# A Mamba, cross-attention and mixture-of-experts layer on one core: the experts' steps planned in two parts, with 16 result buffers and three parts added on TensorE at the end

### Which function is being tuned?

```python
logits = -dist2(x, keys) + x @ rw.T + rb
topv, topi = jax.lax.top_k(logits, 4)
w = jax.nn.softmax(topv, axis=-1)
hidden = gelu(x @ w1[e].T + b1[e])      # 128 -> 512, for each chosen e
exp_out = hidden @ w2[e].T + b2[e]      # 512 -> 128
fused = sum over the four chosen e of w * exp_out
x = layernorm(x + fused)
```

### Which lines change?

1. **Early plan.** TensorE counts the rows of the first six groups (`early_counts`, at lag 3, so in the iteration after the last group's mixer) and VectorE plans 16 full steps from them in 18 operations (`early_plan`, in its order right behind the last group's `neg_max`). SP, TensorE and ScalarE wait only for `plan` at 18 before they begin. SP loads the first eight blocks, writes all 16 pads (each 128 rows now, not 256), and loads the next eight.
2. **Later plan.** The count of all rows (`all_counts`) is issued by TensorE after its first two `up` parts. VectorE does three pieces of the later plan (pads, blocks, pairs) ahead of its first step and eight more behind steps 0 to 7, one each. From step 16 on, all users wait for `plan` at 57. The 56 later steps are four units of 14, with mixed steps at places 6 and 13.
3. **Buffers.** The ring of rows has eight places, in memory that the mixer has left by then, and a place comes free after the `up` of the step eight before. Weights and destinations have a ring of 28 of their own. There are 16 result buffers; the sends of four steps share one of four semaphores. The PSUM banks are dealt out anew: `up` has 0 to 3, `down` 4 and 5, and 6 and 7 stay with the routing and the end.
4. **End.** TensorE adds three of the four parts, VectorE only x2, one part and TensorE's sum. There are three buffers for the sum.

The core of the diff; the memory layout, renamed operands and removed lines of the old plan and loads are cut:

```diff
+EARLY = 16
+EARLY_GROUPS = 6
+LATER = PAIRS - EARLY
+UNIT_AT = (0, 8, 16, 30, 44, 58)
+MIXED_AT = (6, 13)
...
-ROWS_RING, Y_RING, HID_RING = 9, 6, 3
-PART_BUFS = 4
+ROWS_RING, WD_RING, Y_RING, HID_RING = 8, 28, 16, 3
+BATCH = 4
+BATCH_SEMS = Y_RING // BATCH
+PART_BUFS, TOTALS = 4, 3
...
+EARLY_PLANNED, PADS_PLANNED, N_PLAN = 18, 21, 57
...
+            ("v", 1), ("z0", 0), ("seg0", 0), ("seg1", 0), ("x1_T", 1), ("ranks", 2), ("early_counts", 3), ("z1", 0), ("q", 1),
...
+            ("z_gate1", 0), ("neg_max", 1), ("early_plan", 3), ("cb_masked", 0), ("mix0", 0), ("xdt", 0), ("mix1", 0),
...
+        def mixed_no(j):
+
+            u, b = divmod(j - EARLY, UNIT_AT[3] - UNIT_AT[2])
+            return len(MIXED_AT) * u + MIXED_AT.index(b) if j >= EARLY and b in MIXED_AT else None
+
         def two_experts(j):
-            return j % STEPS_UNIT == STEPS_UNIT - 1
+            return mixed_no(j) is not None
...
+        def parts_sem(j):
+
+            return sem(f"parts_sent{j // BATCH % BATCH_SEMS}")
+
         def parts_landed(j):
 
-            return 16 * HALVES * (j // Y_RING + 1)
+            return 16 * HALVES * BATCH * (j // BATCH // BATCH_SEMS + 1)
...
+                eng.dma_start(rows_dram[bass.ds(at[e], P), :], pad_rows[:, 0, :]).then_inc(sem("padded"), 16)
...
+            for p in range(2):
+                sp.wait_ge(sem(f"rows_sent{p}"), 16 * GT * TOPK * EARLY_GROUPS // 2 + 16)
+            sp.wait_ge(sem("plan"), EARLY_PLANNED)
+
+            def load_block(j, cols, at):
+
+                r, n = j % ROWS_RING, len(range(STEP)[cols])
+                halves = rows_dram[bass.ds(at, n), 0:D].bitcast(F16).rearrange("r (a d) -> r a d", a=2)
+                sp.dma_start(xgT[r][:, :, cols], halves, transpose=True).then_inc(sem(f"xg_loaded{r}"), 16)
+                sp.dma_start(row_wd[j % WD_RING][:, cols.start // P:cols.stop // P, :],
+                             rows_dram[bass.ds(at, n), W_COL:ROW_W].rearrange("(i p) w -> p i w", p=P)
+                             ).then_inc(sem(f"xg_loaded{r}"), 16)
+
+            def load_unit(first):
+                pair, n, single, k = unit_entries(first)
+                rows_at = of_unit(first, read_plan(step_row, pair, n, SPE, E * REGION),
+                                  read_plan(step_row, single, k, SPE, E * REGION) if k else [])
+                ex = read_unit(first, SPE)
+                for j in range(first, first + len(rows_at)):
+                    if j == ROWS_RING // 2:
+                        sp.wait_ge(sem("w_low"), 2 * E)
+                    if j >= ROWS_RING:
+                        sp.wait_ge(sem("up"), 2 * (j - ROWS_RING) + 2)
+                    if j >= WD_RING:
+                        sp.wait_ge(parts_sem(j - WD_RING), parts_landed(j - WD_RING))
+                    width = STEP // len(rows_at[j - first])
+                    for h, at in enumerate(rows_at[j - first]):
+                        load_block(j, slice(h * width, (h + 1) * width), at)
+                    m = j + 3
+                    if m < STEPS and two_experts(m):
+                        for e, place in zip(ex[m - first], staged_at(m)):
+                            sp.dma_start(place, w_all[:, bass.ds(e, 1), :].rearrange("p e w -> p (e w)")
+                                         ).then_inc(sem(f"w_staged{mixed_no(m) % 2}"), 16)
+
+            load_unit(UNIT_AT[0])
             pad_experts(sp, SPE, 0)
+            pad_experts(sp, SPE, E // 2)
+            load_unit(UNIT_AT[1])
+
             sp.wait_ge(sem("padded"), 16 * E)
             for p in range(2):
                 sp.wait_ge(sem(f"rows_sent{p}"), 16 * GT * TOPK * GROUPS // 2 + 16)
             sp.wait_ge(sem("plan"), N_PLAN)
...
+            for first in UNIT_AT[2:]:
+                load_unit(first)
...
+            for j in range(STEPS - BATCH * BATCH_SEMS, STEPS, BATCH):
+                sp.wait_ge(parts_sem(j), parts_landed(j))
             for f in range(GROUPS):
                 if f >= PART_BUFS:
-                    sp.wait_ge(sem("sum"), 3 * (f - PART_BUFS + 1))
+                    sp.wait_ge(sem("sum"), 2 * (f - PART_BUFS + 1))
...
-                    dst = row_wd[j % ROWS_RING][:, h, 1:2].bitcast(U32)
+                    dst = row_wd[j % WD_RING][:, h, 1:2].bitcast(U32)
...
-                                            ).then_inc(sem(f"parts_sent{j % Y_RING}"), 16)
+                                            ).then_inc(parts_sem(j), 16)
...
-            pad_experts(act, ACTE, E // 2)
-            act.wait_ge(sem("plan"), N_PLAN)
+            act.wait_ge(sem("plan"), EARLY_PLANNED)
...
+                if j == EARLY:
+                    act.wait_ge(sem("plan"), N_PLAN)
...
+            def early_plan(c, p):
+
+                if not isinstance(c, int) or c != EARLY_GROUPS - 1:
+                    return
+                scratch = onehot[0:1, :, :]
+                dve.wait_ge(sem("counts"), 1)
+                planned(v.tensor_copy(cnt[:, :], banks[0][0:1, 0:E]))
+                planned(v.memset(early_upto, 0.0))
+                planned(v.memset(taken_early, 0.0))
+                full = multiples[:, HALVES::HALVES]
+                n = MULTIPLES // HALVES - 1
+                planned(v.tensor_tensor(scratch[:, :, 0:n], cnt[:, :].unsqueeze(2).to_broadcast([1, E, n]),
+                                        full.unsqueeze(1).to_broadcast([1, E, n]), ALU.is_gt))
+                planned(v.tensor_reduce(n_early, scratch[:, :, 0:n], AX_X, ALU.add))
+                summed_upto(early_upto[:, 1:E + 1], n_early, scratch)
+                planned(v.tensor_scalar(early_upto, early_upto, float(EARLY), None, ALU.min))
+                planned(v.tensor_tensor(taken_early[:, 0:E], early_upto[:, 1:E + 1], early_upto[:, 0:E], ALU.subtract))
+                planned(v.tensor_scalar(per_early, taken_early[:, 0:E], -float(STEP), float(REGION),
+                                        ALU.mult, ALU.add))
+                planned(v.tensor_tensor(scratch, early_upto[:, 1:E + 1].unsqueeze(1).to_broadcast([1, EARLY, E]),
+                                        step_no[:, 0:EARLY].unsqueeze(2).to_broadcast([1, EARLY, E]), ALU.is_le))
+                planned(v.tensor_reduce(step_ef[:, 0:EARLY], scratch, AX_X, ALU.add))
+                planned(v.tensor_tensor(scratch, scratch, per_early.unsqueeze(1).to_broadcast([1, EARLY, E]), ALU.mult))
+                planned(v.tensor_reduce(row_f[:, 0:EARLY], scratch, AX_X, ALU.add))
+                planned(v.scalar_tensor_tensor(row_f[:, 0:EARLY], step_no[:, 0:EARLY], float(STEP),
+                                               row_f[:, 0:EARLY], ALU.mult, ALU.add))
+                planned(v.tensor_scalar(step_row[:, 0:EARLY], row_f[:, 0:EARLY], float(E * REGION), None, ALU.min))
+                plan_words(0, EARLY // WORD, words[:, 0:EARLY // WORD, :])
+                assert n_plan[0] == EARLY_PLANNED
...
+            def plan_pads():
+                dve.wait_ge(sem("counts"), 2)
+                planned(v.tensor_copy(cnt[:, :], late[0][0:1, 0:E]))
+                planned(v.tensor_tensor(pad_f[:, :], cnt[:, :], region_of[0:1, :], ALU.add))
+                planned(v.tensor_copy(pad_at[:, :], pad_f[:, :]))
+                assert n_plan[0] == PADS_PLANNED
+
+            def plan_blocks():
+                planned(v.scalar_tensor_tensor(left, taken_early[:, 0:E], -float(STEP), cnt[:, :], ALU.mult, ALU.add))
+                planned(v.tensor_tensor(over, left.unsqueeze(2).to_broadcast([1, E, MULTIPLES]),
+                                        multiples[:, :].unsqueeze(1).to_broadcast([1, E, MULTIPLES]), ALU.is_gt))
+                planned(v.tensor_reduce(n_blocks, over, AX_X, ALU.add))
+
+            def plan_pairs():
+                second = over.rearrange("p e (m two) -> p e m two", two=HALVES)[:, :, :, 1]
+                planned(v.tensor_reduce(n_pairs, second, AX_X, ALU.add))
+                planned(v.memset(pairs_upto, 0.0))
+                planned(v.memset(n_taken, 0.0))
+
+            def plan_taken():
+                summed_upto(pairs_upto[:, 1:E + 1], n_pairs, before_e)
+                planned(v.tensor_scalar(pairs_upto, pairs_upto, float(LATER), None, ALU.min))
+                planned(v.tensor_tensor(n_taken[:, 0:E], pairs_upto[:, 1:E + 1], pairs_upto[:, 0:E], ALU.subtract))
...
+            def plan_gone():
+                planned(v.tensor_tensor(gone, n_taken, taken_early, ALU.add))
...
+            def plan_per():
+                planned(v.tensor_scalar(per_pair, n_taken[:, 0:E], -float(STEP), float(REGION), ALU.mult, ALU.add))
...
+            def plan_base():
+                planned(v.tensor_scalar(first_rows[:, 0:1], taken_early[:, 0:1], float(STEP), None, ALU.mult))
...
+            def plan_steps(d, first, n, last, per):
                 planned(v.tensor_tensor(d, last.unsqueeze(1).to_broadcast([1, n, E]),
                                         step_no[:, 0:n].unsqueeze(2).to_broadcast([1, n, E]), ALU.is_le))
```

(76 more changed lines are left out.)

196 lines of the change are left out of this document (77 added, 119 removed), and 2 rows, old and new, of tables (DVE_ORDER, PE_ORDER).

### What did one profiled run look like?

The page is one execution under the profiler, slowest core; times in us unless marked ns, Lnnn a source line. Parts: engine busy times, 40 slices in busy tenths (PEclk is TensorE's granted clock), DMA queues, the critical chain, the costliest instruction groups (busy, mean ns, idle before and its releaser), DMA issues. The chain is left out here.

```text
span 615.1 us, 15159 instructions
## 1 busy us (share of the span) xinstructions
PE 484.1 (79%) x4459; PEld 419.6 (68%) x4459; DVE 434.1 (71%) x1131; ACT 367.2 (60%) x857; POOL 385.5 (63%) x406
## 2 busy tenths in 40 slices
PE   3588998989898989897520399999999999995651
PEld 3568797968776777776310288899999998994210
DVE  1657799998999989887367066667666676674475
ACT  0345677676758576665430278678778786873134
POOL 6023234878878787877777147677777776777122
PEclk9999998989899989998555599999999999998786
DMA  7020212232314141413129356474665746654972
GB/s 275 18 75 1 63 64 72 88 110 86 112 40 154 43 151 35 127 37 120 49 91 185 81 117 156 97 156 115 135 156 92 158 92 154 146 116 143 345 270 69
DMA packets 99944, 70.63 MB, mean 115 GB/s; under 512 B 71770, under 2 KB 84706, under 8 KB 98721
## 3 DMA queue, kind: packets, MB, share of 16 engines
q1 hardware_dynamic: 83410, 47.02, 29.2%
q0 software_dynamic: 8768, 17.07, 10.3%
q10 hardware_dynamic: 7696, 5.66, 3.3%
HBM read 28.49 MB, written 24.41 MB: 86 GB/s over the span
## 5 line engine op out<-in xcount | busy, mean ns | idle before, releaser
L649 POOL DMA_INDIRECT parts_dram<-arena x144 | 156.1, 1084 | 69.4 <-issue 40.4
L631 POOL DMA_INDIRECT rows_dram<-rows,pos x128 | 134.1, 1047 | 46.5 <-issue 34.5
L850 ACT ACTIVATE arena<-bank,b_s 128x256 f32<-128x256 f32 (+1 forms) x320 | 124.1, 446 | 38.2 <-PE bank L1356 32.4
L1615 PE MATMUL bank<-w_all,arena 128*128 x512 | 98.0, 220 | 0.9 <-DVE arena L1281 0.9
L1616 PE MATMUL bank<-w_all,arena 128*128 x512 | 97.4, 220 | 0.0
L1354 PE MATMUL bank<-arena,w_all 128*128 128x256 f16 x256 | 70.9, 277 | 33.5 <-DMA arena<-rows_dram 32.0
L1617 PE MATMUL bank<-w_all,arena 128*128 x512 | 97.1, 219 | 0.0
L1290 DVE TENSOR_TENSOR arena<-bank,arena 128x256 f32<-128x256 f32 x72 | 30.6, 424 | 66.9 <-PE bank L1617 60.9
L1355 PE MATMUL bank<-arena,w_all 128*128 128x256 f16 x256 | 70.8, 277 | 0.0
L1356 PE MATMUL bank<-arena,w_all 128*128 128x256 f16 x256 | 70.7, 276 | 0.0
L1273 DVE TENSOR_TENSOR arena<-arena 128x512 f16<-128x512 f32 x72 | 49.2, 684 | 18.3 <-ACT arena L858 18.3
(11 more groups left out here) (247 smaller groups left out, 1373.4 us busy)
## 6 DMA issues: line engine op xcount, KB each, us to landing
rows<-w_all SPq DMA_DIRECT2D x16, 512.0 KB
arena<-parts_dram SPq DMA_DIRECT2D x8, 1024.0 KB, 7.4
w_stage<-in_w1T_dram SPq DMA_DIRECT2D x16, 256.0 KB, 3.9
w_stage<-in_w2T_dram SPq DMA_DIRECT2D x16, 256.0 KB, 2.7
parts_dram<-arena POOLq DMA_INDIRECT x144
arena<-in_xT_dram SPq DMA_DIRECT2D x4, 512.0 KB, 6.6
xT_g<-in_xT_dram SPq DMA_DIRECT2D x8, 256.0 KB, 3.4
arena<-in_x_dram SPq DMA_DIRECT2D x8, 256.0 KB, 3.0
```

What stands on the lines that cost most here:

```text
L631: pool.indirect_dma_start(rows_dram, bass.IndirectOffsetOnAxis(ap=pos[p][:, n:n + 1], axis=0), rows[p][:, t, k, :], None).then_inc(sem(f"r ...
L649: pool.indirect_dma_start(parts_dram, bass.IndirectOffsetOnAxis(ap=dst, axis=0), y_s[j % Y_RING][:, h, :], None, bounds_check=limit, oob_i ...
L850: ins = act.activation(hid[p][:, f, n * width:(n + 1) * width], banks[2 + 2 * p + f // 2][:, at:at + width], ACT.Gelu, bias=b1_s[:, bass.d ...
L1615: mm(ps, hd[:, f, 1, rows_of_h], w2[:, f, 0, :], start=(f == 0), stop=False)
```

### What were the times without the change?

| | us |
|---|---|
| median of 3 runs (lowest to highest) | 616.2 (615.97 to 617.08) |
| the profiled execution: time, and span of its profile | 616.91, 615.1 |
| TensorE, VectorE, ScalarE, POOL busy | 484.1, 434.1, 367.2, 385.5 |

### Faster or slower?

Run time went down by 4.8%.

The changed kernel takes **587.1 us** (median of 4 runs, 585.82 to 591.01) against 616.6 (4 runs, 615.97 to 620.45) of the kernel before on the same chip: a ratio of 0.952 (95% interval 0.946 to 0.958). The forecast was 589, in a range from 581 to 602. The profiled execution took 586.79, with a span of 585.1.

The account below looks back on a forecast made before the run. Three limits: POOL's row sends at the hand-over, TensorE with POOL nearly as full in the expert steps, and a 4.10 us cycle at the end. Gains of 21.5 + 5.5 = 27.0 took 616.91 to 589.9, median 589; range 581 to 602.

Parts of the forecast that it names:

- First product: Hand-over from mixer to experts: TensorE's first expert product starts at 320.6 in place of 348.77, 28.2 us earlier.
- the two ends given: SyncE's 16 pads of 128 rows: each costs between half of 0.9 us and all of it.
- Second count: First step: VectorE waits for the count of all rows, ready 7.9 us after the start, before 4.55: 3.4 back.
- Pieces of the plan: Steps 0 to 7: eight pieces of the later plan exceed VectorE's 0.80 us free per step, 5.1 back.
- Ring and buffers: Expert steps: block places come free earlier, so waits for rows of 3.6 us may go; half taken, 1.8 gained.
- TensorE's side at 546.2: End of the expert steps: TensorE's side, 21.5 us earlier, puts the end of the last send at 546.2.
- POOL's floor at 542.6: End of the expert steps: POOL begins results by 343.9, and 72 steps of 2.76 us end at 542.6.
- 3.6 behind: Expert steps: POOL is next to be late, only 3.6 us behind being the limit itself.
- the rival that was priced at 600: POOL sets the end: both sends of a step take 1.48 us, ending at 557; time 600, chance 0.13.
- End: Adding up and normalising eight groups: cycle falls from 4.10 to about 3.2 us, first sum later; net 5.5 gained.
- The crawl: Early expert steps: VectorE's pieces leave TensorE breaks and it falls to the lower clock; 597 to 605, chance 0.08.
- The rule weighed in the prediction: VectorE and GpSimd lock a shared port for whole instructions; a cast could wait a whole send, up to 2.94 us VectorE work per step.

Follow-up runs that it names:

- the run that undoes it: Changed kernel, but SyncE loads the first 16 steps only when the rows of all eight groups have landed, not six: 615.1 us.
- the balanced run: Changed kernel with TensorE's count of all rows ahead of the first up part and the later plan's pieces balanced over steps 0 to 7: 585.4 us.

### Why the prediction came out as it did

**The sum.** The span fell by 30.0, where 27.0 was forecast. The mixer's 2.2 of that is luck, as nothing was forecast there; without it 27.8 is left, in which the steps lost 2.3 less than forecast, and the end, the sends behind the last result and the first product gave 1.6 less together.

**First product.** 28.2 predicted, 27.9 found, and 27.5 by the run that undoes it. The early plan costs the last group 0.47 (its residual comes 6.30 behind the maximum, before 5.83), where 0.5 was said. The pads took 0.68 each (10.95 / 16), between the two ends given, and no step waited for the ninth block.

**Second count.** 3.4 predicted; VectorE's first hidden values come 7.27 behind the start in place of 7.9, so 2.7. The run with the count first gives the same 2.7 back there, and 1.8 behind the maximum, as its first product is 0.9 later. One trace doesn't settle the size: in the seven other runs that keep this order the values come 7.1 to 8.2 behind the start.

**Pieces of the plan.** This term, 5.1, was mis-sized. The pieces did about what was said where they stand: the results of steps 5, 6 and 7 come 3.0, 0.9 and 0.5 more than 2.76 behind the one ahead, against 3.0, 1.0 and 0.3. But the sum of count and pieces was 8.5, and 6.2 was found (5.4 when the same kernel ran again). The step that failed is the comparison with a clean stretch: the steps before had losses of their own between the results of steps 0 and 8, in VectorE's timeline of the kernel before:

```profile
356.69 0.42 DVE L1290 TENSOR_TENSOR arena<-bank,arena 128x256 f32<-128x256 f32 x1 [0.17 <-PE bank L1617]
361.22 0.42 DVE L1290 TENSOR_TENSOR arena<-bank,arena 128x256 f32<-128x256 f32 x1 [2.57 <-PE bank L1617]
...
381.37 0.42 DVE L1290 TENSOR_TENSOR arena<-bank,arena 128x256 f32<-128x256 f32 x1 [0.80 <-PE bank L1617]
```

Eight steps of 2.76 are 22.1, and these took 24.7: 2.6 lost (1.8 of it at the second result, 4.53 behind the first, and 0.7 at one unit's read). The new ones lose 5.5 there in all. The difference, 2.9, and the later first result, 3.3, make the 6.2.

**Ring and buffers.** 1.8 predicted, 1.9 found, but the half that was taken came out by luck. All of the waits for rows are gone, not half; in their place the four reads of 14 steps delay results by 6.0 in all, where the six reads of nine steps behind step 8 cost 4.2 before. And the 1.9 is not clear of the spread: from step 8's result to the last it takes 181.8 before, 180.3 with the old ring in the run with the end alone, and 178.9 in the changed kernel run again. That 16 result buffers are what lets TensorE start was too much: 8 do as well, and with 4 it starts at the same place and stops at the fifth result.

**What sets the end of the steps.** The prediction chose the later of two ends: TensorE's side at 546.2, POOL's floor at 542.6. This choice held by little in one execution and not in the other. With the mixer's 2.2 put back, the last send ended at 544.6. POOL had 2.1 us of idle time, ahead of step 56's two sends:

```profile
497.50 1.26 POOL L703 DMA_INDIRECT parts_dram<-arena  x1 [1.12 <-DVE arena L1398]
...
500.31 1.22 POOL L703 DMA_INDIRECT parts_dram<-arena  x1 [1.54 <-DVE arena L1398]
```

Beyond the 0.30 of issue that is 0.8 for the first, which waits for step 56's result (496.28, late by TensorE's break), and 1.2 for the second. The second sends the other half of the same result, which is ready, so this 1.2 is not TensorE's, though the view names VectorE; the same send stands still in the kernel before too (1.73 at 525.04), and why is not shown. So, as the steps lost 2.3 less than forecast, TensorE held POOL up by 0.8 and not by 3.6, and when the same kernel ran again POOL had no idle time and set the end itself. "3.6 behind" was right as a warning: POOL is the limit now. In the balanced run the last send came 2.6 earlier because the 2.1 of idle time went and the sends took 1.1 less, while the row sends ahead of them ended 0.6 later behind the maximum; a gain on TensorE's side could bring no more. It isn't the rival that was priced at 600: the sends kept their pair of 2.76, row sends or not.

**End.** The cycle of 3.2 came out at 3.23, the first sum later by 1.7 (5.55 behind the first add, before 3.84), inside the 0.98 to 1.9. Net 4.7 here, 5.3 in the run with the end alone, for 5.5; in the other traces with this end, in its order, it is 4.3 to 6.0.

**The other rivals.** The crawl was there in two short spells, the windows at 0.57 and 0.79 to 0.88; their price lies within the 6.2. SyncE, which was no rival at all, turned out to be the third stream near its limit, as the runs with a later plan show.

**The shared port.** From 333.7 to 341.1 POOL sent rows back to back (0.96 each, the last 1.06, 0.30 between two). VectorE's results came each 2.76 in that time, with 0.6 to 0.8 of plan in each step: its own work stayed at the 1.96 of before, and its casts at 0.42. The rule weighed in the prediction (the Trainium skill, SBUF — State Buffer, "SBUF: two separate sides"), by which the loser waits for the whole instruction, would have shown as steps longer by whole sends of about 1 us each. The trace doesn't agree for these sends. What the prediction read from two sends, 1.17 beside a cast and 0.98 without, is borne out: in the changed kernel's profile the 65 result sends with most of a cast beside them took 1.19 on the mean, the 77 with none 0.98, while a cast inside a send's time took 0.42 each time. So what is lost there is POOL's time, and POOL is the limit.

### What carries over to other kernels?

When a stretch is moved earlier, list for each engine what it still has to do from its own first possible start to its last instruction (here TensorE 2.76 a step, POOL 2.76, SyncE 2.93 with a head start); the latest of these ends is the time, and a gain on any other engine stops there. Work put into a gap must be compared with what the gap lost before, not with a clean stretch. And before such work is spread out, ask who waits for its last piece.

### What did the runs show of the hardware that was not expected?

The making of a result send took 1.07 to 1.08 us on the mean in every kernel, and 0.30 of issue lay ahead of each (155.4 us busy for the 144 after the change, 156.1 before it): nothing tried here moved that price. 128-row pads cost 0.68 each in SyncE's queue, where 256-row ones took 0.9 while ScalarE issued eight of its own: half the rows save a quarter, as far as the two can be compared. TensorE's break ahead of a unit's first up part, where it reads the plan, delays a result by 0.7 with nine steps to a unit, and by 0.9 to 4.0 with 14; it differs from execution to execution of the same instructions, and why is open, as no run took the read out.
